# A third state buffer in a selective scan, and ScalarE's program of the scan written out with constant counts

## The edit

`hst` gets a third buffer, and the scan of step k waits for the readers of step k - 3 in place of k - 2. ScalarE's loop over n, which ran with register operands and register-valued waits, is written out in Python with constants, in the same order of operations. `rw` is allocated later, in the part of the kernel that uses it.

```diff
--- before.py
+++ after.py
@@ -102,7 +102,6 @@
         rstd = sb(whole, "rstd", [P, NTA])
         ssq = sb(whole, "ssq", [P, NTA])
         rnorm = sb(whole, "rnorm", [P, NTA])
-        rw = sb(whole, "rw", [P, 2, NTA * NE])
         SA, CA, GA, SB, CB, GB = range(6)
 
 
@@ -754,10 +753,11 @@
                     NU = ND // HB
                     RN = 2
                     NC = 2
+                    HR = 3
                     dBT = [sb(ph, f"dBT{b}_{q}", [P, NC, DI]) for q in range(2)]
                     dg = [sb(ph, f"dg{b}_{q}", [P, TPC - NC, P]) for q in range(2)]
                     dA = [sb(ph, f"dA{b}_{q}", [P, ND, BANK]) for q in range(2)]
-                    hst = [sb(ph, f"hst{b}_{q}", [P, ND, BANK]) for q in range(2)]
+                    hst = [sb(ph, f"hst{b}_{q}", [P, ND, BANK]) for q in range(HR)]
                     hc = [sb(ph, f"hc{b}_{q}", [P, ND, BANK]) for q in range(2)]
                     cbc = [sb(ph, f"cbc{b}_{r}", [P, RN, BANK]) for r in range(2)]
                     hlast = sb(ph, f"hlast{b}", [P, ND, NS])
@@ -839,27 +839,29 @@
                     def _(act):
                         act.sem_inc(s_last, FREE_LAST)
 
-                        def scale_b(c, n, q):
-
-                            k = c * NS + n
+                        def scale_b(k):
+
+                            c, n = divmod(k, NS)
+                            q = k % 2
                             act.wait_ge(s_dBu, k * NU - 2 * NU + NU + FREE_DBU)
                             for i in range(TPC):
                                 dst, src = (dBT[q][:, i, :], duT[:, c * TPC + i, :]) if i < NC else (dg[q][:, i - NC, :], ident[:])
-                                last = nc.scalar.activation(dst, src, ACT.Copy, scale=bT[:, c * TPC + i, ds(n, 1)])
+                                last = nc.scalar.activation(dst, src, ACT.Copy, scale=bT[:, c * TPC + i, n:n + 1])
                             last.then_inc(s_dbt, 1)
 
-                        def decay(c, n, q):
-
-                            k = c * NS + n
+                        def decay(k):
+
+                            c, n = divmod(k, NS)
                             for m in range(ND):
                                 act.wait_ge(s_scan, k * ND - 2 * ND + m + 1 + FREE_SCAN)
-                                nc.scalar.activation(dA[q][:, m, :], xd[:, m, c * BANK:(c + 1) * BANK], ACT.Exp,
-                                                     scale=a_neg[:, m, ds(n, 1)]).then_inc(s_dA, 1)
-
-                        def save_last(k, n, q):
-
+                                nc.scalar.activation(dA[k % 2][:, m, :], xd[:, m, c * BANK:(c + 1) * BANK], ACT.Exp,
+                                                     scale=a_neg[:, m, n:n + 1]).then_inc(s_dA, 1)
+
+                        def save_last(k):
+
+                            n = k % NS
                             act.wait_ge(s_scan, k * ND + ND + FREE_SCAN)
-                            nc.scalar.activation(hlast[:, :, ds(n, 1)], hst[q][:, :, BANK - 1:BANK],
+                            nc.scalar.activation(hlast[:, :, n:n + 1], hst[k % HR][:, :, BANK - 1:BANK],
                                                  ACT.Copy).then_inc(s_last, 1)
 
                         def keep_y(c):
@@ -869,36 +871,15 @@
                                 last = nc.scalar.activation(duT[:, c * TPC + i, :], yT[:, i, :], ACT.Copy)
                             last.then_inc(s_keep, 1)
 
-                        scale_b(0, 0, 0)
-                        for c in range(CH):
-                            decay(c, 0, 0)
-                            if c:
-                                save_last(c * NS - 2, NS - 2, 0)
-                            scale_b(c, 1, 1)
-                            decay(c, 1, 1)
-                            if c:
-                                save_last(c * NS - 1, NS - 1, 1)
-                            scale_b(c, 2, 0)
-                            decay(c, 2, 0)
-                            save_last(c * NS, 0, 0)
-                            scale_b(c, 3, 1)
-                            if c:
-                                keep_y(c - 1)
-                            decay(c, 3, 1)
-                            save_last(c * NS + 1, 1, 1)
-                            scale_b(c, 4, 0)
-                            with act.Fori(4, NS - 3, 2) as n:
-                                for q in range(2):
-                                    decay(c, n + q, q)
-                                    save_last(c * NS + n + (q - 2), n + (q - 2), q)
-                                    scale_b(c, n + (q + 1), 1 - q)
-                            decay(c, NS - 2, 0)
-                            save_last(c * NS + NS - 4, NS - 4, 0)
-                            scale_b(c, NS - 1, 1)
-                            decay(c, NS - 1, 1)
-                            save_last(c * NS + NS - 3, NS - 3, 1)
-                            if c + 1 < CH:
-                                scale_b(c + 1, 0, 0)
+                        scale_b(0)
+                        for k in range(CH * NS):
+                            decay(k)
+                            if k >= 2:
+                                save_last(k - 2)
+                            if k + 1 < CH * NS:
+                                scale_b(k + 1)
+                            if k % NS == 2 and k > NS:
+                                keep_y(k // NS - 1)
                         keep_y(CH - 1)
 
                     @block.gpsimd
@@ -911,7 +892,7 @@
                                 pool.wait_ge(s_cb[r], 16 * (g // 2 + 1))
                             pool.wait_ge(s_acc, k + 1 - 2 + FREE_ACC)
                             pool.wait_ge(s_scan, k * ND + ND + FREE_SCAN)
-                            nc.gpsimd.tensor_tensor(hc[w][:], hst[w][:], cbc[r][:, w, :].unsqueeze(1)
+                            nc.gpsimd.tensor_tensor(hc[w][:], hst[k % HR][:], cbc[r][:, w, :].unsqueeze(1)
                                                     .to_broadcast([P, ND, BANK]), ALU.mult).then_inc(s_hc, 1)
 
                     @block.vector
@@ -929,9 +910,9 @@
                                     dve.wait_ge(s_dBu, k * NU + f + 1 + FREE_DBU)
                                 dve.wait_ge(s_dA, k * ND + m + 1)
                                 if m == 0:
-                                    dve.wait_ge(s_last, k + 1 - 2 + FREE_LAST)
-                                    dve.wait_ge(s_hc, k + 1 - 2 + FREE_HC)
-                                nc.vector.tensor_tensor_scan(hst[q][:, m, :], dA[q][:, m, :], dBu[f][:, j, :],
+                                    dve.wait_ge(s_last, k + 1 - HR + FREE_LAST)
+                                    dve.wait_ge(s_hc, k + 1 - HR + FREE_HC)
+                                nc.vector.tensor_tensor_scan(hst[k % HR][:, m, :], dA[q][:, m, :], dBu[f][:, j, :],
                                                              hlast[:, m, n:n + 1], ALU.mult, ALU.add).then_inc(s_scan, 1)
 
                         for c in range(CH):
@@ -1052,6 +1033,7 @@
 
         with ExitStack() as ffn:
             hs = sb(ffn, "hs", [P, NTA * C])
+            rw = sb(ffn, "rw", [P, 2, NTA * NE])
             vec = sb(ffn, "vec", [P, 4, C])
             s_vec = sem("vec")
             with ExitStack() as att:
```

## The program it belongs to

```python
def _selective_scan(u, delta, A, Bm, Cm, Dp):
    ...
    def step(h, inp):
        d_t, u_t, B_t, C_t = inp
        dA = jnp.exp(d_t[..., None] * A)
        dBu = (d_t * u_t)[..., None] * B_t[:, None, :]
        h = dA * h + dBu
        y = jnp.einsum('bdn,bn->bd', h, C_t)
        return (h, y)
    h0 = jnp.zeros((u.shape[0], u.shape[2], A.shape[1]), u.dtype)
    _, ys = jax.lax.scan(step, h0, (du, uu, Bu, Cu))
    return jnp.swapaxes(ys, 0, 1) + u * Dp
```

## Baseline

| | before |
|---|---|
| time, median of 3 (lowest to highest) | 4400.59 us (4400.56 to 4401.42) |
| profiled execution: its time / its span | 4399.44 us / 4397.7 us |
| PE busy (share of the span) | 3889.4 us (88%) |
| DVE busy | 3403.4 us (77%) |
| ACT busy | 2770.8 us (63%) |
| POOL busy | 2511.3 us (57%) |
| mean granted TensorE clock | 0.942 |
| window 900 to 1200 us, all in a scan: DVE / PE / POOL / ACT busy | 294.99 / 287.37 / 283.13 / 279.41 of 300 us |

### Profiler output for the unedited kernel

The page is one execution under the profiler, slowest core; times in us unless marked ns, Lnnn a source line. Parts: engine busy times, 40 slices in busy tenths (PEclk is TensorE's granted clock), DMA queues, the critical chain, the costliest instruction groups (busy, mean ns, idle before and its releaser), DMA issues. The chain is left out here.

```text
span 4397.7 us, 82620 instructions
## 1 busy us (share of the span) xinstructions
PE 3889.4 (88%) x25872; PEld 3217.2 (73%) x25872; DVE 3403.4 (77%) x3847; ACT 2770.8 (63%) x5623; POOL 2511.3 (57%) x746
## 2 busy tenths in 40 slices
PE   4689999999999855999999999998399988979999
PEld 2289999999999623999999999995355555456666
DVE  6799999999999577999999999993744444762222
ACT  2699999999999327999999999992200033031111
POOL 1189999999999412999999999992100000010000
PEclk7699999999999976999999999999599999969999
DMA  2022222222222210222222222221100000010000
GB/s 75 34 53 57 53 55 55 53 57 53 54 57 53 63 43 20 53 57 53 53 57 53 55 55 53 56 54 53 34 0 0 0 10 1 0 38 10 10 10 10
DMA packets 103862, 176.53 MB, mean 40 GB/s; under 512 B 9296, under 2 KB 31440, under 8 KB 102736
## 3 DMA queue, kind: packets, MB, share of 16 engines
q1 hardware_dynamic: 103760, 175.44, 15.9%
HBM read 161.78 MB, written 13.63 MB: 40 GB/s over the span
## 5 line engine op out<-in xcount | busy, mean ns | idle before, releaser
L934 DVE TENSOR_TENSOR_SCAN hst<-dA,hlast,dBu 128x512 f32<-128x512 f32 x2048 | 2430.6, 1258 | 53.1 <-POOL hc L914 33.6
L914 POOL TENSOR_TENSOR hc<-hst,cbc 128x2048 f32<-128x2048 f32 x512 | 2334.1, 4559 | 166.5 <-DVE hst L934 145.6
L856 ACT ACTIVATE dA<-xd,a_neg 128x512 f32<-128x512 f32 x2048 | 1304.9, 708 | 0.0
L804 PE MATMUL dBu<-dg,duT 128*128 128x128 f32 x8192 | 1251.5, 275 | 0.0
L804 PEld LDWEIGHTS dBu<-dg,duT 128*128 128x128 f32 x8192 | 1078.3, 192 | 0.0
L812 PE MATMUL yT<-ident,hc 128*128 128x128 f32 x8192 | 979.3, 273 | 8.1 <-POOL hc L914 8.1
L812 PEld LDWEIGHTS yT<-ident,hc 128*128 128x128 f32 x8192 | 912.1, 141 | 9.1 <-POOL hc L914 9.1
L802 PE MATMUL dBu<-ident,dBT 128*128 128x128 f32 x4096 | 812.1, 280 | 119.0 <-DVE hst L934 96.5
L848 ACT ACTIVATE dBT<-duT,bT 128x512 f32<-128x512 f32 x1024 | 684.4, 716 | 169.7 <-PE dBu L804 165.2
L802 PEld LDWEIGHTS dBu<-ident,dBT 128*128 128x128 f32 x4096 | 490.1, 141 | 217.1 <-DVE hst L934 205.2
L1486 DVE SCALAR_TENSOR_TENSOR hs<-psm,rw,hs 128x256 f32 x256 | 112.2, 479 | 324.1 <-PE psm L1448 324.0
(11 more groups left out here) (192 smaller groups left out, 2779.6 us busy)
## 6 DMA issues: line engine op xcount, KB each, us to landing
cbc<-c_dram SPq DMA_DIRECT2D x256, 512.0 KB, 4.9
u_dram<-u SPq DMA_DIRECT2D x8, 1024.0 KB, 3.9
ur<-u_dram SPq DMA_DIRECT2D x8, 1024.0 KB, 7.1
resid<-in_x SPq DMA_DIRECT2D x8, 512.0 KB, 7.9
w<-in_w SPq DMA_DIRECT2D x4, 1024.0 KB, 9.3
out<-resid SPq DMA_DIRECT2D x8, 512.0 KB, 2.9
wq<-in_qkv SPq DMA_DIRECT2D x6, 512.0 KB, 7.4
wmod<-in_wmod SPq DMA_DIRECT2D x1, 1536.0 KB, 6.7
```

The source lines that it names most:

```text
L804: last = nc.tensor.matmul(dst, duT[:, c * TPC + i, cols], dg[q][:, i - NC, :], start=True, stop=True)
L856: nc.scalar.activation(dA[q][:, m, :], xd[:, m, c * BANK:(c + 1) * BANK], ACT.Exp, scale=a_neg[:, m, ds(n, 1)]).then_inc(s_dA, 1)
L914: nc.gpsimd.tensor_tensor(hc[w][:], hst[w][:], cbc[r][:, w, :].unsqueeze(1) .to_broadcast([P, ND, BANK]), ALU.mult).then_inc(s_hc, 1)
L934: nc.vector.tensor_tensor_scan(hst[q][:, m, :], dA[q][:, m, :], dBu[f][:, j, :], hlast[:, m, n:n + 1], ALU.mult, ALU.add).then_inc(s_scan, 1)
```

## Forecast, written ahead of the run

VectorE was taken as the bound, with GpSimd's two-buffer loop on top; TensorE's loop would come next, saving 20 to 30 us, and ScalarE's program nothing: 4400.6 - 26 = 4375 us, range 4350 to 4395.

## Timing with the edit

Faster: a run takes 0.94% less time than it did.

| | before | after |
|---|---|---|
| time, median of 4 (lowest to highest) | 4400.93 us (4400.56 to 4401.42) | 4360.69 us (4357.82 to 4362.58) |
| ratio, 95% interval | | 0.9906 [0.9894, 0.9918] |
| profiled execution: its time / its span | 4399.44 / 4397.7 us | 4357.82 / 4356.0 us |
| scan stages (first scan's start to last one's end): first / second batch item | 1236.6 / 1237.9 us | 1217.9 / 1218.0 us |
| one step, mean away from the ends of a stretch | 4.833 us | 4.758 us |

The kernel is 40.2 us faster. The two scan stages give 38.6 us of the profiled executions' difference of 41.7, so the gain lies where the change acts; the other 3.1 us are less than the 4.8 us over which the four times after spread.

A forecast was written before the change was run, and what follows sets the result against it.

The forecast's parts named there:

- the loop that was taken away: In the scan over 64 states: scan k ends, GpSimd multiplies for 4.55 us, then scan k+2 may write the same `hst` buffer.
- the one that took its place: TensorE's half `dBu`, sum into `yT` and next half `dBu`, from a scan's end to the scan two steps on.
- the size of the step between them: GpSimd's loop to TensorE's, in the scan: 0.04 to 0.06 us saved a step, 20 to 30 us over 512.
- ScalarE's written-out program: On ScalarE: removes register work from an engine that isn't awaited in steady state; given no gain.
- The forecast's other side: ScalarE's long program late, or `dA` and `dBT` the new wait: 0.05 us a step added, 4426 us; slower by over 0.2%: 0.05.
- about 0.1 us shorter over two steps: TensorE's loop against GpSimd's in the scan, counting TensorE's earlier start; saves 0.04 to 0.06 us a step.
- The early start: After a scan's end TensorE starts at 705.29 against GpSimd's 705.40; counted toward its loop being about 0.1 us shorter.
- the bound, with one loop on top: In the scan: VectorE, 2430.6 us busy and 53.1 idle, is the bound, with GpSimd's two-buffer loop added.
- The upper bound: In the scan, if nothing replaced GpSimd's edge: a step falls from about 4.85 to 4.71 us, 60 to 70 us in all.

## Afterwards

### Why the prediction held, and which term was too small

The time fell from 4400.93 to 4360.69 us, by 40.2 us. The forecast was 26 us, 4375 us with a range of 4350 to 4395. The direction, the loop that was taken away and the one that took its place were right; the size of the step between them was too small, and it came as near as it did partly by luck.

**The main cause.** The first scan of step k could start only when GpSimd had finished its product of step k - 2 and so freed one of two state buffers. With three buffers and this one wait put back the kernel took 4399.13 us, a ratio of 0.9995 [0.9985, 1.0005] to before; with the third buffer alone, and ScalarE's loop as it was, it took 4360.98 us. So the whole gain is this edge. In the trace before, the loop over two steps is, for even steps: the last scan of a step ends, GpSimd starts 0.17 us later, works 4.56 us, the first scan of the step after next starts 0.13 us after that, and the step's four scans last 4.80 us: 9.66 us, or 4.83 a step, which is what the steps measure.

The Trainium skill, "Perfetto Trace Analysis", section "Optimization Strategy", says that the same gap, repeating on the engine that should be full, can mean too few buffers. The trace agrees: the first scan of every second step came, on average, 1.40 us after its predecessor where 1.17 is the pace, and a third buffer took the cause away.

**ScalarE's written-out program: nothing, as forecast.** With it alone, and two state buffers as before, the kernel took 4399.32 us, ratio 0.9997 [0.9988, 1.0007]. The exponentials were finished over 5 us before the scan that reads them in either form, so the register work was never waited for. The forecast's other side, that the longer program would arrive late or `dA` become the wait and the time 4426 us, didn't show either: 0.81 MB of instruction traffic in place of 0.57, on a stage no slower.

**The next loop is TensorE's, as forecast.** From the end of step k's last scan it makes the second half of the next `dBu`, the sum into `yT` and the first half of the `dBu` of step k + 2, without a pause. After the change: 0.056 + 4.626 + 0.038, then 4.80 us of scans, 9.52 us over two steps, 4.76 a step; measured 4.758. One transposition more on TensorE (0.11 us) brought 4389.06 us, half of 0.11 us on each of 512 steps; leaving out one of the 16 transposing sums into `yT` in 480 of the 512 steps brought 4334.59 us. Leaving out two brought 4325.71, where the four scans themselves are the limit, 4 x 1.171 = 4.69 us.

**The step that was mis-sized.** The forecast took TensorE's loop to be "about 0.1 us shorter over two steps" than GpSimd's, 0.04 to 0.06 us a step. It measured 0.150 us shorter over two steps (2 x 4.833 - 2 x 4.758), 0.075 a step, 38 us over 512. Two errors stand behind the 0.1, and they pull apart.

- A hand-over was missing, the time from the end of one engine's record to the start of the next engine's. I compared when the two engines ended, 0.04 us apart, but GpSimd's end is followed by the scan after 0.13 us and TensorE's after 0.04. That is 0.09 us over two steps, some 24 us of the kernel.
- The early start was counted without its price. From the same scan's end TensorE starts 0.11 us sooner and works 0.07 us longer (4.63 against 4.56), so it ends 0.04 sooner, and 0.04 is all that the forecast's own rows give. That would have been 0.02 us a step and a gain of 10 us; the 0.1 of the forecast put some 16 us on top that no row supports.

With both put right the difference for an even step is 0.11 shorter at the start, 0.07 longer in the work and 0.09 shorter in the hand-over, 0.14 us in all, against 0.150 measured. The second error hid most of the first: that 26 us is within 14 us of the measured gain is luck to that extent.

The forecast also called VectorE the bound, with one loop on top. VectorE's own pace, 4.69 us a step, held neither before (4.83) nor after (4.76); it did only with two sums left out.

The upper bound, 60 to 70 us if nothing took the loop's place, was too low. The forecast's own figures, 4.85 and 4.71 us a step, give 0.14 x 512 = 72 us, and by the measured steps it is (4.833 - 4.686) x 512 = 75 us. The change gave about half of that.

**A full engine that still waits.** After the change VectorE's records cover 299.61 of 300 us in the middle of the scan, and yet 0.11 us less on TensorE in most steps made the kernel 26 us faster. Records of two scans with nothing between them overlap by 0.08 us (1.25 long, 1.17 apart), so a wait of up to 0.08 us shows as no idle time. The Trainium skill, "Perfetto Trace Analysis", section "DVE / Act Engine Instruction", says that a record runs from the start of execution until the write is acknowledged, while the next instruction may begin its reads when the one before has finished executing; the overlap agrees with that. The same page, section "Identifying the Most-Contended Engine", says to take the engine with the highest occupancy first; here that is VectorE. The runs show a gain from an engine that is less full: TensorE, at 291.68 of 300 us busy (279.73 in weight loads, by which that page judges it). They don't show that VectorE would have given none, since its scans are 4.80 of the loop's 9.52 us and no run made them faster.

### What to carry to other kernels

When engines work in a ring, write each loop as end to start, work, end to start, with the hand-overs of its own engines, and compare the sums: the loop that holds next is the one with the next largest sum, not the engine with the next largest busy share. Where records of an engine overlap, count starts (the pitch), since busy time hides waits shorter than the overlap; here an engine that was 99.9% busy still waited 0.10 us in every second step. A third buffer pays as much as the distance to the next loop, and adding or leaving out one small instruction on the suspected engine shows within one run whether it holds that loop.

### What the runs showed of the hardware that I had not expected

- Hand-overs differ by engine and direction, and where the one engine waits for the other they hardly vary (medians in us, at a granted clock of 1.00): VectorE's end to TensorE's start 0.056; TensorE's modelled end to VectorE's start 0.038; VectorE's end to GpSimd's start 0.144 in odd and 0.170 in even steps; GpSimd's end to VectorE's start 0.132. GpSimd's start came later in about 10 of 408 steps of a kernel, by up to 0.47 us after the scan; why it did at the longest of these is open.
- The 128x512 fp32 scan takes 1.171 us from start to start, in every kernel here, with GpSimd busy beside it in 283 to 291 of 300 us. The Trainium skill, "DVE: opcode table, instruction layouts, handler registers and perf-mode slots", section "Datapath and trigger behaviour", says that this operation runs at half throughput. With the 0.96 GHz of "VectorE: DVE Perf Modes", section "Specifications", an estimate for 512 elements is 1.07 us; the trace has 1.171, so by this estimate about 0.10 us of each would be fixed cost; no run here varied the length to show it.
- A first scan that had waited is recorded at 1.28 us, not 1.25 (medians), and its successor starts 1.197 us after it in place of 1.171. The length alone doesn't show a wait: with two sums left out the records ran from 1.24 to 1.28 us with every scan 1.171 us after the one before.
